# Attention over four batches: a loop on three engines, and the same bodies written out

## The chip, the cores and the metric

One core of a Trainium2 chip. The metric is the device time of one execution in microseconds (us).

## The reference

The input x has 8 batches of 512 tokens of 128 numbers. The output is x, plus attention with 16 heads of 64 over the normalised x, plus a mixture of 31 experts (three chosen for each token) with a shared expert.

```python
x = L0_attn_hidden_states
xn = _layernorm(x, axis=-1)
x = x + _L0_attn_ref(xn, Wq, Wk, Wv, Wo, rel_bias_table) + _L0_ffn_ref(xn, ...)
...
scores = jnp.einsum('bqhd,bkhd->bhqk', q, k) * scale + position_bias
probs = jax.nn.softmax(scores, axis=-1)
ctx = jnp.einsum('bhqk,bkhd->bqhd', probs, v).reshape(B, S, H * dh)
attn_output = ctx @ Wo
```

## The kernel before

The kernel gives each engine one stream of instructions, and semaphores set the order between the streams. After a prologue (normalising, the shared expert, routing) comes the attention of batches 0 and 1, written out; then the experts, which run over the core in groups of token slots (`expert_steps`, with a loop of its own on each engine); then the attention of batch 2, written out, of batches 3 to 6 in a loop, and of batch 7, written out, with `close_phase` at the end.

The attention of one batch is the function `attend`, of which PE (TensorE, L1130), DVE (VectorE, L650) and ACT (ScalarE, L836) each have their own. A batch has 64 score steps `m`: eight head pairs of eight steps each. In a step PE computes a 128 x 512 block of scores in two matmuls, a high part (L1143) and a low part (L1144); DVE adds the position bias and takes the minimum (L662, after a memset in L661); ACT takes the exponential (L847); PE turns the block (`turn_probs`, L1060), ACT copies it (L821), and PE multiplies with the values half a pair at a time (L1080). The projections of later head pairs (L987 to L989), the values of the next batch and the mixing of heads (L1091) are spread over the steps. A batch's body therefore holds work of the batch before and of the batch after, and successive bodies join without a barrier: PE waits for DVE two scores back (`shifted`), DVE for PE's score (`scored`), ACT for DVE.

In batches 3 to 6 the body is built once per engine, under a loop whose batch number `i` is a register; in the other batches `i` is a Python number. Inside the loop a semaphore is waited for against a count worked out from `i`, outside against a constant. The three loops are those of L792 (DVE), L966 (ACT) and L1246 (PE). At the loop's end each engine jumps back to the head of its body, three times for four batches.

SP loads the tokens and the shared outputs of later batches in a loop of its own (L357), and POOL (GpSimd) gathers the chosen experts' rows and adds them up in `combine` (L438), in two loops (L470, L477). For batch `i` of the loop, `combine` waits for `finish(i - 1)` on DVE (L544), which is in the second head pair of batch `i`, and then runs an addition (L456), a multiplication (L458) and three additions (L463). ACT stores a batch's output in the third head pair of the next (`store`, L882).

Of the kernel before, what the change touches and what calls it, by code (L numbers as in the profile page):

```python
# [18 lines left out]
B, S, D = 8, 512, 128  # L19
# [24 lines left out]
EARLY = 2  # L44
# [7 lines left out]
def attention_moe(nc, x, Wq, Wk, Wv, Wo, table, ws1, bs1, ws2, bs2, expert_rows, Be2, Wr, br, onehot, out):  # L52
    ctx = ExitStack()
    with ctx:
# [426 lines left out]
        def _(dve):  # L481
# [64 lines left out]
            def copy_values(i, j):  # L546
                _, bank_no, t, half = V_PLAN[j]
                dve.wait_ge(v_projected, cnt(V_COUNT * i + j + 1))
                dve.wait_ge(attended, cnt(2 * HP * i - (0 if half else HP)))
                w.tensor_copy(v[half][:, t, :], proj_bank[bank_no][:, :]).then_inc(v_ready, 1)  # L550
# [220 lines left out]
            def step(g, s, k):  # L771
                if k is not None or g < GROUPS:

                    dve.wait_ge(ye_projected, cnt(g - W_RING + 1))
                    _, numbers = nc.values_load_multi_w_load_instructions(expert_of[0:1, bass.ds(g * GROUP, GROUP - 1)], engines=[mybir.EngineType.DVE], min_val=0, max_val=E - 1)  # L775
                    for t, e in enumerate(numbers):
                        last = w.tensor_copy(we[:, s % W_RING, t, :], experts[:, bass.ds(e, 1), :].rearrange("p a w -> p (a w)"))  # L777
                    last.then_inc(we_ready, 1)
                if k is not None or g >= LAG:
                    slot = (s - LAG) % W_RING  # L780
                    dve.wait_ge(ye_projected, cnt(g - LAG + 1))
                    dve.wait_ge(ye_stored[slot], dma(k * (UNROLL // YE_RING) + (s - LAG) // YE_RING if k is not None else (g - LAG) // YE_RING))
                    w.tensor_copy(ye[:, slot, :], bank[4 + s % 2][:, :]).then_inc(ye_ready, 1)  # L783
# [5 lines left out]
            for j in range(V_BEFORE):  # L789
                copy_values(EARLY, j)  # L790
            attend(EARLY, False, True, False)
            with dve.Fori(EARLY + 1, B - 1) as i:  # L792
                attend(i, False, False, False)
            attend(B - 1, False, False, True)
            close_phase(B - 1, False)
# [2 lines left out]
        def _(act):  # L798
# [164 lines left out]

            expert_steps(act, step)
            attend(EARLY, True, False)
            with act.Fori(EARLY + 1, B - 1) as i:  # L966
                attend(i, False, False)
            attend(B - 1, False, True)
            close_phase(B - 1)
# [4 lines left out]
        def _(pe):  # L974
# [69 lines left out]
            def project_values(i, j, queries, shared, keys_):  # L1044
                _, bank_no, t, half = V_PLAN[j]
                pe.wait_ge(v_ready, cnt(V_COUNT * i + j))
                if bank_no == 0:
                    pe.wait_ge(q_low_ready, cnt(queries))
                    pe.wait_ge(shares_ready, cnt(shared))
                else:  # L1050
                    pe.wait_ge(k_ready, cnt(2 * keys_))
                product(proj_bank[bank_no][:, :], lambda x: xnT[:, x, t * P:(t + 1) * P],
                        lambda x: wv[:, x, half * S:(half + 1) * S]).then_inc(v_projected, 1)
# [189 lines left out]
            for j in range(V_BEFORE):  # L1243
                project_values(EARLY, j, EARLY * HP + 2, EARLY * HP, EARLY * HP + 1)
            attend(EARLY, True, False)
            with pe.Fori(EARLY + 1, B - 1) as i:  # L1246
                attend(i, False, False)
            attend(B - 1, False, True)
            close_phase(B - 1, True)
# [46 lines left out]
```

## Time and profile before

| | us |
|---|---|
| median of three runs | 1181.5 |
| lowest and highest run | 1169.75, 1182.33 |
| the profiled execution | 1181.33 |
| its span, from the first to the last instruction | 1179.9 |
| PE busy with matmuls | 1106.2 |
| DVE busy | 873.5 |
| ACT busy | 874.6 |
| POOL busy | 307.1 |

The rows below come from the profiled execution, and times in them are counted from the span's start. Batch 3 begins on PE at about 549 us, batch 7 at about 1046 us. PEld is TensorE's loading of weights, which runs beside its matmuls; PEldq, DVEq and ACTq are instructions of an engine's sequencer. A matmul's end in the records is modelled, so two that overlap are no contradiction.

### The profile page before, as it was taken

What the parts mean: (1) busy time and instruction counts of PE and PEld (TensorE: products, weight loads), DVE (VectorE), ACT (ScalarE), POOL (GpSimd) and SP (SyncE); (2) the same over time, 40 slices, a digit from 0 to 9 for tenths busy, and PEclk for the clock granted to TensorE, in tenths of its full rate; (3) what the DMA queues carried; (4) which work ended last, traced back from release to release, by engine and by line L of the source; (5) the groups of instructions that cost most, each with busy time, mean ns of one, the idle gap of its engine ahead of it and who ended that gap; (6) DMA issues with size and microseconds to landing.
All of it is one profiled execution on the core that took longest, in us unless ns stands there. A gap on an engine that the chain in (4) does not pass through costs nothing.

```text
span 1179.9 us, 24200 instructions
## 1 busy us (share of the span) xinstructions
PE 1106.2 (94%) x6997; PEld 790.8 (67%) x6997; DVE 873.5 (74%) x2723; ACT 874.6 (74%) x2022; POOL 307.1 (26%) x343
## 2 busy tenths in 40 slices
PE   2979999999989989999999999999999999999997
PEld 1546667777668866666777677666766677676764
DVE  5768987787735568878777777777777787778773
ACT  3747877788846667777788778876788788887885
POOL 1300677750011157770330025000700060002000
PEclk9978999999999999999999999999999999999999
DMA  6890112110267721110110002000100020000000
GB/s 218 300 342 1 40 65 89 67 41 6 78 210 206 214 82 48 50 49 8 48 28 1 3 22 55 1 2 23 55 2 1 4 66 10 1 2 21 1 1 10
DMA packets 67573, 72.90 MB, mean 62 GB/s; under 512 B 6449, under 2 KB 55376, under 8 KB 67184
## 3 DMA queue, kind: packets, MB, share of 16 engines
q1 hardware_dynamic: 36496, 35.56, 9.4%
q0 software_dynamic: 8224, 19.41, 5.4%
q10 hardware_dynamic: 22720, 16.32, 4.2%
q8 instruction: 63, 1.03, 0.4%
q14 instruction: 70, 0.57, 0.2%
HBM read 41.34 MB, written 29.93 MB: 60 GB/s over the span
## 4 chain that ended last, share of the span: by engine, by line
PE 78%; DVE 7%; issue 7%; DVEq 3%; DMA 2%; ACT 2%; SPq 0%; ACTq 0%
PE bank L1080 20%; PE bank L1060 18%; PE bank L1143 9%; PE bank L1144 9%; PE bank L1091 5%; PE bank L987 4%; PE bank L989 3%; PE bank L988 3%; DVEq L775 3%; PE bank L1067 2%; DVE ctxT L528 2%; DMA arena<-_attn_hidden_states_dram 1%; DVE arena L783 1%; DVE arena L777 1%; PE bank L1018 1%
## 5 line engine op out<-in xcount | busy, mean ns | idle before, releaser
L847 ACT ACTIVATE arena<-arena,zmin 128x512 f32<-128x512 f32 x512 | 371.6, 726 | 158.1 <-DVE zmin L662 154.0
L662 DVE CUSTOM_DVE_ANT_0 arena<-bank,strip 128x512 f32<-128x512 f32 x512 | 350.9, 688 | 105.3 <-issue 94.7
L821 ACT COPY arena<-bank 128x512 f32<-128x512 f32 x512 | 295.1, 577 | 60.7 <-PE bank L1060 57.1
L1060 PE MATMUL bank<-mirror,arena 128*128 128x128 f32 x2048 | 316.0, 277 | 12.9 <-ACT arena L821 12.9
L1060 PEld LDWEIGHTS bank<-mirror,arena 128*128 128x128 f32 x2048 | 241.8, 141 | 122.9 <-ACT arena L847 41.0
L1143 PE MATMUL bank<-keys,q_high 128*128 128x512 f32 x512 | 250.2, 489 | 15.5 <-issue 5.7
L1080 PE MATMUL bank<-arena 128*64 128x256 f32 x2048 | 250.6, 387 | 0.7 <-DVE arena L550 0.7
L1080 PEld LDWEIGHTS bank<-arena 128*64 128x64 f32 x2048 | 136.8, 137 | 104.1 <-issue 40.5
L1144 PE MATMUL bank<-keys,q_low 128*128 128x512 f32 x512 | 204.3, 399 | 0.0
L1143 PEld LDWEIGHTS bank<-keys,q_high 128*128 128x128 f32 x512 | 97.7, 191 | 44.4 <-issue 29.5
L456 POOL TENSOR_TENSOR xin_rest<-xr,xin_rest 128x512 f32<-128x512 f32 x8 | 10.3, 1284 | 431.5 <-DVE o L544 431.4
L1144 PEld LDWEIGHTS bank<-keys,q_low 128*128 128x128 f32 x512 | 98.4, 192 | 22.5 <-issue 14.4
L452 POOL DMA_INDIRECT picked<-expert_outputs,slot_b x96 | 92.9, 968 | 34.2 <-issue 29.3
L847 ACT ACTIVATION_READ_ACCUMULATOR arena<-arena,zmin 128x1 f32 x512 | 98.0, 191 | 0.0
L512 DVE TENSOR_TENSOR keys<-bank,keys 64x512 fp32r<-64x512 f32 x128 | 88.1, 689 | 10.2 <-ACT keys L814 6.4
L500 DVE SCALAR_TENSOR_TENSOR q_low<-bank,q_own 64x512 fp32r<-64x512 f32 x128 | 87.8, 686 | 3.9 <-ACT q_own L809 3.0
L661 DVE MEMSET zmin<- 128x1 f32 x512 | 30.2, 59 | 74.9 <-PE bank L1144 69.9
L814 ACT CAST keys<-bank 64x512 fp32r<-64x512 f32 x128 | 74.7, 583 | 1.9 <-PE bank L989 0.3
L1091 PE MATMUL bank<-ctxT,wo 128*128 128x512 f32 x128 | 69.5, 625 | 2.7 <-DVE ctxT L528 1.2
L415 POOL DMA_INDIRECT expert_slots<-xr,slot_of x48 | 48.5, 1011 | 79.9 <-DVE slot_of L595 65.6
L507 DVE CAST q_high<-q_own 64x512 fp32r<-64x512 f32 x128 | 62.4, 487 | 2.1
L508 DVE CAST q_high<-q_own 64x512 fp32r<-64x512 f32 x128 | 57.9, 452 | 1.7
(176 smaller groups left out, 1341.5 us busy)
## 6 DMA issues: line engine op xcount, KB each, us to landing
expert_slots<-picked SPq DMA_DIRECT2D x16, 512.0 KB, 11.4
picked<-expert_slots SPq DMA_DIRECT2D x32, 256.0 KB, 3.0
expert_outputs<-arena ACTq DMA_DIRECT2D x32, 256.0 KB, 3.2
strip<-bias_by_position SPq DMA_DIRECT2D x16, 448.0 KB, 5.7
xr<-normalised POOLq DMA_DIRECT2D x12, 256.0 KB, 3.3
arena<-in_expert_rows_dram ACTq DMA_DIRECT2D x1, 2698.5 KB, 9.6
arena<-_attn_hidden_states_dram SPq DMA_DIRECT2D x8, 256.0 KB, 8.5
normalised<-arena SPq DMA_DIRECT2D x2, 1024.0 KB, 6.0
```

Of the source, the lines that this page charges most:

```text
L452: g.indirect_dma_start(out=picked[:, t, k, :], out_offset=None, in_=expert_dram[:, :], in_offset=bass.IndirectOffsetOnAxis(ap=slot_b[:, t, ...
L500: last = w.scalar_tensor_tensor(reversed_rows(q_low[own, parity, a, :]), tiles(proj_bank[0][own, :]), -SCALE, reversed_rows(q_own[own, :]. ...
L512: w.tensor_tensor(keys[half_of(1 - a), parity, a, :], proj_bank[1][half_of(a), :], keys[half_of(a), parity, a, :].bitcast(F32), ALU.subtra ...
L662: w.tensor_tensor_reduce(out=probs[:, m % RING, :], in0=score_bank[m % 2][:, :], in1=strip[:, u, (QT - 1 - qt) * P:(QT - 1 - qt) * P + S], ...
L814: a_.copy(keys[half_of(a), parity, a, :], proj_bank[1][half_of(a), :]).then_inc(k_high_ready, 1)
L821: a_.copy(pT[:, half % 2, a, :, m % 2 * P:(m % 2 + 1) * P], turn_bank[m % 2][:, :].rearrange("p (k q) -> p k q", k=QT)).then_inc(pT_ready, 1)
L847: a_.activation(tile, tile, ACT.Exp, bias=zmin[:, k:k + 1], scale=-1.0, accum_out=psums[:, parity, qt, a:a + 1]).then_inc(exped, 1)
L1060: last = T.transpose(turn_bank[m % 2][:, kt * P:(kt + 1) * P], probs[:, m % RING, kt * P:(kt + 1) * P], mirror[:, :])
L1080: last = T.matmul(ctx_bank[half_of(a), rows], v[h * 2 // H][:, kt, h % (H // 2) * DH:(h % (H // 2) + 1) * DH], pT[:, part, a, kt, :], star ...
L1091: T.matmul(att_bank[:, :], wo[:, hp, :], ctxT[:, hp % 2, :], start=hp == 0, stop=hp == HP - 1).then_inc(mixed, 1)
L1143: T.matmul(score_bank[m % 2][:, :], q_high[:, parity, a, rows], keys[:, parity, a, :], start=True, stop=False)
L1144: T.matmul(score_bank[m % 2][:, :], q_low[:, parity, a, rows], keys[:, parity, a, :], start=False, stop=True).then_inc(scored, 1)
```

## The change

On DVE, ACT and PE the loop over batches 3 to 6 becomes a Python loop, so that the body of `attend` is written out four times with constants for `i`. The loops of SP and POOL stay as they are.

```diff
             attend(EARLY, False, True, False)
-            with dve.Fori(EARLY + 1, B - 1) as i:
+            for i in range(EARLY + 1, B - 1):
                 attend(i, False, False, False)
             attend(B - 1, False, False, True)
...
             attend(EARLY, True, False)
-            with act.Fori(EARLY + 1, B - 1) as i:
+            for i in range(EARLY + 1, B - 1):
                 attend(i, False, False)
             attend(B - 1, False, True)
...
             attend(EARLY, True, False)
-            with pe.Fori(EARLY + 1, B - 1) as i:
+            for i in range(EARLY + 1, B - 1):
                 attend(i, False, False)
             attend(B - 1, False, True)
```

## Rows read from the trace of the kernel before

**Rows 1.** Page, part 1: busy us, share of the span, instructions
```profile
PE 1106.2 (94%) x6997; PEld 790.8 (67%) x6997; DVE 873.5 (74%) x2723; ACT 874.6 (74%) x2022; POOL 307.1 (26%) x343
```

**Rows 2.** Page, part 4: chain that ended last, by engine
```profile
PE 78%; DVE 7%; issue 7%; DVEq 3%; DMA 2%; ACT 2%; SPq 0%; ACTq 0%
```

**Rows 3.** Windows, batches 3 to 6: stretch, length, busy us by engine, clock, DMA
```profile
549.60:674.18 124.58, 121.53 (x772) 85.72 (x770) 95.57 (x292) 98.95 (x228) 21.64 (x21) 1.00 0.07 19
674.18:799.20 125.02, 121.51 (x772) 85.74 (x770) 95.49 (x291) 97.91 (x225) 21.50 (x21) 1.00 0.07 19
799.20:923.64 124.44, 121.53 (x772) 85.73 (x770) 95.50 (x291) 97.92 (x225) 21.49 (x21) 1.00 0.07 19
923.64:1046.16 122.52, 121.25 (x771) 85.80 (x770) 95.32 (x291) 96.87 (x223) 21.50 (x21) 1.00 0.07 19
```

**Rows 4.** Windows, the first six head pairs of batch 4 and of batch 7
```profile
674.18:765.10 90.92, 90.71 (x578) 64.23 (x576) 71.26 (x217) 71.54 (x165) 21.50 (x21) 1.00 0.09 25
...
1046.16:1137.08 90.92, 90.72 (x578) 64.23 (x576) 71.28 (x218) 72.57 (x168) 7.90 (x5) 1.00 0.03 8
```

**Rows 5.** Waits, 549.6 to 1046.2 us: in total, times, longest
```profile
PE bank L1143 <- issue: 5.7, 3, 2.2
```

**Rows 6.** Timeline, PE's low score products around four seams: start, length
```profile
670.53 0.39 PE L1144 MATMUL bank<-keys,q_low 128*128 128x512 f32 x1
674.18 0.39 PE L1144 MATMUL bank<-keys,q_low 128*128 128x512 f32 x1
...
795.10 0.39 PE L1144 MATMUL bank<-keys,q_low 128*128 128x512 f32 x1
799.20 0.39 PE L1144 MATMUL bank<-keys,q_low 128*128 128x512 f32 x1
...
920.13 0.39 PE L1144 MATMUL bank<-keys,q_low 128*128 128x512 f32 x1
923.64 0.39 PE L1144 MATMUL bank<-keys,q_low 128*128 128x512 f32 x1
...
1044.56 0.39 PE L1144 MATMUL bank<-keys,q_low 128*128 128x512 f32 x1
1046.16 0.39 PE L1144 MATMUL bank<-keys,q_low 128*128 128x512 f32 x1
```

**Rows 7.** The loops' three lines: ns min/median/max, first and last start
```profile
L1246 PEldq COMPARE_BRANCH  x4: 83/3366/3891, 670.0 to 1044.1; - x4
...
L792 DVEq ALU_OP  x4: 40/40/40, 671.2 to 1045.2; - x4
L792 DVEq COMPARE_BRANCH  x4: 55/60/63, 671.3 to 1045.3; - x4
...
L966 ACTq COMPARE_BRANCH  x4: 40/45/54, 671.9 to 1045.9; - x4
```

**Rows 8.** DMA queues: packets, MB, share; 640:660, 669:675, 674.18:765.10 us
```profile
q8 instruction: 1, 0.02, 0.4%
...
q8 instruction: 2, 0.03, 2.4%
...
q8 instruction: 5, 0.08, 0.4%
```

**Rows 9.** Timeline, POOL's multiplication in batch 2 and in batch 4
```profile
442.46 3.03 POOL L458 TENSOR_TENSOR picked<-picked,gate_b 128x1536 f32<-128x1536 f32 x1 [0.31 <-DMA picked<-expert_outputs,slot_b]
...
702.07 2.77 POOL L458 TENSOR_TENSOR picked<-picked,gate_b 128x1536 f32<-128x1536 f32 x1
```

**Rows 10.** Timeline, DVE's casts in batches 2 and 4, its last addition
```profile
440.51 1.93 DVE L507 CAST q_high<-q_own 64x512 fp32r<-64x512 f32 x1
...
443.64 2.13 DVE L507 CAST q_high<-q_own 64x512 fp32r<-64x512 f32 x1
...
700.00 0.69 DVE L544 TENSOR_TENSOR o<-bank,xin_rest 128x512 f32<-128x512 f32 x1
...
712.04 0.41 DVE L507 CAST q_high<-q_own 64x512 fp32r<-64x512 f32 x1
```

## The prediction

> **What bounds the kernel now.** I read the page first, then the waits, then the trace of the batches that the change touches. In the page's shares TensorE has work for 94% of the span [rows 1], and the chain that ended last lies on PE for 78% of the span [rows 2]. So PE bounds the kernel on the whole, but that says nothing of a loop; for that I cut the span into the four batches 3 to 6, at the start of each batch's first low score product (L1144) [rows 3]. The clock is full there (1.00), the number of instructions per batch is the same up to lost records, and PE is busy for the same 121.5, 121.5, 121.5 and 121.3 us. The lengths are not the same: 124.58, 125.02, 124.44 and 122.52 us. The first three windows end in a jump back to the loop's head, the last one in falling out of the loop. So what differs, about 2 us a batch, is not work.
>
> Next I asked where in a batch it lies. The first 90.92 us of a batch, six of its eight head pairs, hold the same number of PE instructions with the same busy time in a batch of the loop and in batch 7, which is written out already; windows of this length over batches 3, 5 and 6, three rows more, agree to 0.01 us of PE's time [rows 4]. So inside a batch a loop costs nothing that can be seen, although its waits have to work out their counts in registers: the pace is set by PE's own matmuls, and the register instructions run beside them.
>
> What is left is the seam. In the list of waits, for the stretch of batches 3 to 6, PE stood idle in front of L1143, the first score product, three times and 5.7 us in all, with nothing that the profile shows to wait for ("issue") [rows 5]. Three is the number of jumps back. The score products on both sides of each seam give the price in full [rows 6]: from the last score of a batch to the first of the next it is 674.18 - 670.53 = 3.65, 799.20 - 795.10 = 4.10 and 923.64 - 920.13 = 3.51 us. Where no jump lies between, at the loop's exit, it is 1046.16 - 1044.56 = 1.60 us, and the entry reads the same. So a jump costs 2.05, 2.50 and 1.91 us.
>
> The branches themselves tell whose stall it is [rows 7]. PE's takes 83 ns at its shortest and 3.37 us at the median of four: three are taken, one is not. VectorE's and ScalarE's are recorded with 0.06 and 0.05 us; whether those engines stall as well can't be read from these rows, and need not be, since the change takes away all three. In the six microseconds around the first seam q8, the queue with the larger blocks of code, which I take for PE's, fetched two blocks, against one in twenty microseconds inside the batch before [rows 8]. So I read the stall as this: a jump back sends PE to fetch the head of the body again, and what it had in hand runs out first.
>
> **The change, part by part.** It removes the loops around `attend` on PE (L1246), DVE (L792) and ACT (L966), and writes their four bodies out. The bodies keep their order on each engine. The loops on SP and POOL stay.
>
> - Jumps removed: three on each of the three engines. The engines meet at every score (PE writes it, DVE shifts it, ACT takes the exponential), so their stalls lie over each other and count once: 2.05 + 2.50 + 1.91 = 6.46 us. A second reading is the difference of whole batches, 124.58 + 125.02 + 124.44 - 3 x 122.52 = 6.48 us [rows 3]. The idle time alone, 5.7 us [rows 5], leaves out that the first matmul behind a gap runs longer in the records and that the pipeline fills again; I keep it as the low bound.
> - Upper bound of the same term: could the stall also have cost time further on, or saved some? The six pairs behind a seam take 90.92 us after a jump (batch 4) and after none (batch 7) [rows 4]. Nothing is caught up and nothing lost later, so the seam's price is the whole of it.
> - Waits: the counts become constants, so the instructions that work them out go away. I cost this at nothing, by the equal 90.92 us. The cover is PE's stream of matmuls; were it gone, so that DVE set the pace, the gain would be about 0.04 us a wait, the time of one register instruction [rows 7].
> - Straight code added: three more bodies on each engine, fetched in order. In the 90.92 us of the loop's batch 4 q8 fetched five blocks, and as many in those of the written-out batch 7 [rows 8], so a body streams either way. Bound below: nothing. Bound above: a late block, priced as a seam, in the second rival.
> - SP and POOL: no instruction of theirs changes. ACT's store of the output, inside the body, gets a fixed address in place of a computed one; it lies off PE's path, and batch 7's own `store(6)` has that form within the 90.92 us. Zero.
> - A rule that speaks against the change: PE's untaken branch is 0.083 us, and DVE's and ACT's records are 0.04 to 0.06 us [rows 7]. The Trainium skill ("Advanced Engine Details and Errata", Control Flow Timing) gives a compare-and-branch about 108 ns. By that alone three jumps would be worth an estimated 0.3 us and the time would be 1181.0 us. PE's median of 3.37 us does not agree with it for taken jumps of this length.
>
> What is late next, when the seams are gone, is PE's next score at its usual 1.60 us step, as at the loop's exit. Neither DVE nor ACT holds it there, with the same work on both sides.
>
> Sum: the profiled execution took 1181.33 us (span 1179.9 and 1.4 around it), and 1181.33 - 6.46 = 1174.87, so 1174.9 us. It stands 0.2 us below the median of the three runs, 1181.5; from that median it is 1175.0.
>
> **The rivals.**
>
> *The stall is not the jump's* (4%). If only the branch's own time goes, the gain is 3 x 0.083 = 0.25 us, and the time 1181.1 us. For it: DVE's and ACT's branches are short in the records, and written-out code must be fetched as well. Against it: an exit seam of 1.60 us, with the same bodies on both sides [rows 6]. The Trainium skill's figure for a branch ("Advanced Engine Details and Errata", Control Flow Timing) belongs to this case.
>
> *Straight code comes late* (slower, 3%). If a PE block in written-out code is fetched too late, each such block costs what a seam does, 2.15 us. From four late blocks on (6.46 / 2.15 = 3) the kernel is slower than before; with all five in each of the three added bodies late it is 15 x 2.15 = 32 us, 1207 us. Against it: batch 7 reads five blocks in order and loses nothing in 90.92 us.
>
> *POOL meets DVE's casts* (slower, 3%). In batch 2, POOL's multiplication (L458, 3.03 us) lies over DVE's casts of the queries (L507), which take 1.93 and 2.13 us there, not 0.41 [rows 9, 10]. In batch 4 the same multiplication is over at 704.84 and the next casts begin at 712.04. Only if POOL slid by over 7 us against DVE would they meet, at some 1.5 + 1.7 = 3.2 us a batch: 1174.9 + 4 x 3.2 = 1187.7 us. Against it: POOL is released by DVE's L544 of the same batch, which starts 2.07 us ahead of the multiplication [rows 9, 10], so the two move together.
>
> *The kernel runs in the lower of its times* (10%). One of the three runs before took 1169.75 us, 11.75 below the median, and no view of one execution says why. If the runs after fall there, it is 1169.75 - 6.46 = 1163.3 us.
>
> **How the numbers follow.** The full seam price has 80%: 1174.9 us, its own range 1174.4 to 1176.0 (5.7 as the low bound of the gain, and 0.5 for spread). The four rivals take the other 20%. Its own range would hold 8 in 10 only if the case itself held no spread, and the runs before do spread; so the range reaches down to the lower time, 1163, and up to 1179, where about a third of the gain is left. The case without a gain and the two slower ones are outside, one in ten together. About 1% is what a measurement of this kernel can tell from no change, some 11.8 us, and the forecast is a gain of 0.55%. Faster by over 1%: the lower time, and a little for medians of few runs, 0.12. Slower by over 1%: part of the late blocks, 0.03. Within 1%: 0.85.
>
> **What would show it.** Right, if in the changed kernel the steps between score products at the seams of batches 3/4, 4/5 and 5/6 are 1.60 us; if batches 3 to 6 each take 122.5 us; if the wait of L1143 on "issue" and the three long branches are gone, and PE's busy time is the same; and if the first six pairs still take 90.92 us. Wrong, if gaps of about 2 us on "issue" stand elsewhere on PE, DVE or ACT at block fetches, or if DVE's L507 grows past 0.5 us in batches 3 to 6. A time that moves with the stretch before 420 us, which the change doesn't touch, would be neither.

## The result, and the profile after

The changed kernel takes 1176.28 us at the median of 20 runs, the kernel before 1182.41 us at the median of 20 runs on the same chip. The ratio is 0.995, with a 95% interval from 0.9928 to 0.9972: 0.5% faster, within the 1% that the prediction called no change. The forecast was 1174.9 us and a gain of 6.46 us; the medians lie 1182.41 - 1176.28 = 6.13 us apart.

The profiled execution after took 1172.24 us, span 1170.8. First its windows over batches 3 to 6, cut at the same instruction as [rows 3] (stretch, length, busy us with instructions of PE, PEld, DVE, ACT and POOL, clock, DMA share, GB/s), and, in the last row, the first six head pairs of batch 4, as in [rows 4]:

```profile
547.00:669.54 122.54, 121.26 (x771) 85.82 (x770) 95.38 (x292) 97.92 (x226) 21.64 (x21) 1.00 0.07 19
669.54:792.04 122.50, 121.21 (x771) 85.83 (x770) 95.40 (x292) 97.95 (x226) 21.46 (x21) 1.00 0.07 19
792.04:914.56 122.52, 121.25 (x771) 85.85 (x770) 95.42 (x292) 97.93 (x226) 21.46 (x21) 1.00 0.07 19
914.56:1037.08 122.52, 121.24 (x772) 85.83 (x770) 95.39 (x292) 97.94 (x226) 21.49 (x21) 1.00 0.07 19
...
669.54:760.46 90.92, 90.72 (x578) 64.24 (x576) 71.33 (x218) 72.62 (x168) 21.46 (x21) 1.00 0.09 25
```

All four batches now have the length that only the last one had, and the inside of a batch has stayed as it was: from its first score to the first of the seventh head pair batch 4 takes 90.89 us before and 90.88 after. The four together take 1037.08 - 547.00 = 490.08 us, against 1046.16 - 549.60 = 496.56 before [rows 3]: 6.48 us less. The seam itself, as the timeline of PE after shows it (start, length), is 669.54 - 667.95 = 1.59 us, where [rows 6] has 3.65:

```profile
667.95 0.39 PE L1144 MATMUL bank<-keys,q_low 128*128 128x512 f32 x1
669.54 0.39 PE L1144 MATMUL bank<-keys,q_low 128*128 128x512 f32 x1
```

Of the page after, the span, the two queues that fetch code (packets, MB, share), and the chain that ended last by engine:

```profile
span 1170.8 us, 22953 instructions
...
q8 instruction: 55, 0.90, 0.3%
q14 instruction: 51, 0.42, 0.1%
...
PE 80%; DVE 8%; issue 5%; DMA 2%; ACT 2%; DVEq 2%; SPq 1%; ACTq 0%
```

The list of waits for batches 3 to 6 has no wait of PE's L1143 on "issue" any more [rows 5], and in the chain "issue" fell from 7% to 5% [rows 2]. Written-out code is fetched less than the loop's: 55 blocks on q8 and 51 on q14, where the page before has 63 and 70.

The two profiled spans differ by 1179.9 - 1170.8 = 9.1 us, 2.6 more than these batches explain. These 2.6 us lie in stages ahead of the change: batch 0 took 1.9 us less in this execution and the experts 0.9 less (batch 2 took 0.3 more), with half-clock stretches, in which TensorE's granted clock is 0.50, at other places.

### The profile page after: what moved, and what is told of

Read it like the earlier page. It is cut to its first block, busy times and chain, and to the rows that moved or that the text cites. A ratio compares the mean times of both kernels' runs of the same rounds, so it can differ in the third digit from the quotient of the medians.

```text
span 1170.8 us, 22953 instructions
## 1 busy us (share of the span) xinstructions
PE 1102.7 (94%) x6997; PEld 789.4 (67%) x6997; DVE 872.1 (74%) x2723; ACT 874.7 (75%) x2022; POOL 307.0 (26%) x343
## 4 chain that ended last, share of the span: by engine, by line
PE 80%; DVE 8%; issue 5%; DMA 2%; ACT 2%; DVEq 2%; SPq 1%; ACTq 0%
PE bank L1080 20%; PE bank L1060 19%; PE bank L1144 9%; PE bank L1143 9%; PE bank L1091 5%; PE bank L987 4%; PE bank L989 3%; PE bank L988 3%; PE bank L1067 2%; DVE ctxT L528 2%; PE bank L1230 2%; DVEq L775 1%; PE bank L1237 1%; DMA arena<-_attn_hidden_states_dram 1%; DMA arena<-in_expert_rows_dram 1%
## 5 line engine op out<-in xcount | busy, mean ns | idle before, releaser
L662 DVE CUSTOM_DVE_ANT_0 arena<-bank,strip 128x512 f32<-128x512 f32 x512 | 350.7, 688 | 108.2 <-issue 97.7
L1143 PE MATMUL bank<-keys,q_high 128*128 128x512 f32 x512 | 250.0, 488 | 9.9 <-DVE zmin L662 4.9
L1143 PEld LDWEIGHTS bank<-keys,q_high 128*128 128x128 f32 x512 | 97.8, 191 | 37.3 <-issue 25.0
L512 DVE TENSOR_TENSOR keys<-bank,keys 64x512 fp32r<-64x512 f32 x128 | 88.1, 688 | 10.2 <-ACT keys L814 6.5
L500 DVE SCALAR_TENSOR_TENSOR q_low<-bank,q_own 64x512 fp32r<-64x512 f32 x128 | 87.8, 686 | 3.6 <-ACT q_own L809 2.7
L507 DVE CAST q_high<-q_own 64x512 fp32r<-64x512 f32 x128 | 61.9, 483 | 2.1
```

Source lines behind the costliest of these rows:

```text
L500: last = w.scalar_tensor_tensor(reversed_rows(q_low[own, parity, a, :]), tiles(proj_bank[0][own, :]), -SCALE, reversed_rows(q_own[own, :]. ...
L512: w.tensor_tensor(keys[half_of(1 - a), parity, a, :], proj_bank[1][half_of(a), :], keys[half_of(a), parity, a, :].bitcast(F32), ALU.subtra ...
L662: w.tensor_tensor_reduce(out=probs[:, m % RING, :], in0=score_bank[m % 2][:, :], in1=strip[:, u, (QT - 1 - qt) * P:(QT - 1 - qt) * P + S], ...
L1143: T.matmul(score_bank[m % 2][:, :], q_high[:, parity, a, rows], keys[:, parity, a, :], start=True, stop=False)
```

## The experiments

The measure for most of them is the stretch from PE's first low score product of batch 3 to that of batch 7, "the four batches" below: 496.56 us before, 490.08 after. Ratios are to the kernel before, from runs on the same chip.

**Which engine's jump costs?** The theory is that PE's stall is the price and the others' are covered by slack; the rival, that any engine's jump holds all three.

*Only PE written out:*

```diff
-            with pe.Fori(EARLY + 1, B - 1) as i:
+            for i in range(EARLY + 1, B - 1):
```

> PE's loop over batches 3 to 6 is written out, those of DVE and ACT stay. Measure: the stretch from PE's first low score product (L1144) of batch 3 to that of batch 7, 496.56 us before and 490.08 after the change, 6.48 apart; the step of PE over each seam is 3.65, 4.10, 3.51 us before and 1.60 after. Theory (the stall that sets the price is PE's; DVE and ACT have slack at the seam): DVE and ACT come up to 1.6 us late to a batch's first block, and catch up within two score steps, so 490.1 to 491.5 us, PE's steps 1.60, and 1175 to 1176.5 us in all beside a before of 1181.5 to 1182.5. Rival (any engine that jumps costs the whole stall, because each score needs all three): 495 to 496.5 us and 1180 to 1182 us.

*Only DVE and ACT written out* (the other two lines of the change):

```diff
-            with dve.Fori(EARLY + 1, B - 1) as i:
+            for i in range(EARLY + 1, B - 1):
...
-            with act.Fori(EARLY + 1, B - 1) as i:
+            for i in range(EARLY + 1, B - 1):
```

> The loops of DVE and ACT are written out, PE's stays. Same measure. Theory (PE's jump is the price): 496.0 to 496.6 us, PE's seam steps 3.5 to 4.1, the wait of L1143 on issue still three times and 5 to 6 us, no gain in all. Rival (the three stalls make one another longer, as their blocks of code are fetched at the same time): PE's steps shorten to 2.5 to 3.2, 493 to 495 us, 2 to 4 us faster in all.

With PE alone written out the four batches take 493.23 us, between the two expectations: neither held. The ratio is 0.9943 (0.9903 to 0.9982). Batch 3 is down to 122.53 us, but a batch that DVE and ACT begin with a jump still takes about 1 us more (123.66, 123.56 and 123.48 us). The rows are batches 3 and 4:

```profile
549.77:672.30 122.53, 121.26 (x771) 85.85 (x770) 95.41 (x292) 97.85 (x226) 21.64 (x21) 1.00 0.07 19
672.30:795.96 123.66, 121.44 (x771) 85.81 (x770) 95.47 (x292) 97.72 (x226) 21.48 (x21) 1.00 0.07 19
```

The timeline of that kernel shows where, behind the seam of batches 3 and 4 (start, length, idle before and what ended it):

```profile
674.67 0.06 DVE L661 MEMSET zmin<- 128x1 f32 x1 [2.23 <-PE bank L1144]
...
677.21 1.38 DVE L500 SCALAR_TENSOR_TENSOR q_low<-bank,q_own 64x512 fp32r<-64x512 f32 x2
...
678.74 0.52 PE L1067 MATMUL bank<-mirror,arena 128*128 128x128 f32 x3 [0.92 <-DVE q_low L500]
```

PE's first score of batch 4 is there at 672.30, but DVE, back from its jump, takes up batch 4 only at 674.67. It has made up most of that by the third step, but not all: PE's `turn_shares` (L1067) needs DVE's low queries (L500) and waits 0.92 us.

With DVE and ACT written out and PE's loop kept, nothing is gained: ratio 1.0 (0.9964 to 1.0035). PE's wait on "issue" stands as in [rows 5], and the seams step in 3.55, 3.79 and 3.85 us:

```profile
PE bank L1143 <- issue: 5.6, 3, 2.0
```

The four batches take 498.09 us there. That is 1.5 us more than before, and has a cause of its own. The last two rows are the window of batch 6 and the 3.4 us in it in which the granted clock was 0.50:

```profile
922.76:1046.88 124.12, 122.87 (x771) 86.54 (x770) 95.38 (x291) 96.86 (x223) 21.50 (x21) 0.99 0.07 19
923.20:926.60 3.40, 3.40 (x10) 1.72 (x10) 1.93 (x8) 1.29 (x3) 0.00 (x0) 0.50 0.00 0
```

The clock fell to the lower of its two levels (1.2 GHz) 0.4 us into the batch, right behind the third jump's gap, and batch 6 took 124.12 - 122.52 = 1.60 us more than in [rows 3]. The stretches of PE's gaps alone leave 498.09 - 1.60 = 496.5 us, as before.

*PE and DVE written out, and PE and ACT written out*, to tell DVE's jump from ACT's:

> PE and DVE are written out, ACT alone keeps the loop over batches 3 to 6. Measure: the stretch from PE's first low score product of batch 3 to that of batch 7: 496.57 us before, 490.07 after the change, 493.23 with PE alone written out, where 1.05 us a jump stayed, in the step from a batch's third score to its fourth. Theory (ACT's jump has slack, and DVE's is what stayed): 490.1 to 490.5 us. Rival (what stayed is ACT's): 492.5 to 493.5 us.

> PE and ACT are written out, DVE alone keeps the loop. Same measure. Theory (DVE's jump is what stayed with PE alone written out): 492.5 to 493.5 us, with the long step again between a batch's third and fourth score. Rival (ACT's is): 490.1 to 490.5 us.

With only ACT jumping, the four batches take 490.10 us: ACT comes to the seam late (its own step is 2.60 us, not 1.41), but nobody waits for it. With only DVE jumping they take 492.90 us, and what is left is (492.90 - 490.08) / 3 = 0.94 us a jump, in the step from the third score to the fourth (2.27 us in place of 1.34). The theory held in both. Ratios: 0.9932 (0.9907 to 0.9958) and 0.9956 (0.9931 to 0.9981).

**Is it a price per jump, and is it the jump?**

*Two batches in the loop's body, so one jump in place of three:*

```diff
-            with pe.Fori(EARLY + 1, B - 1) as i:
-                attend(i, False, False)
+            with pe.Fori(0, 2) as r:
+                for j in range(2):
+                    attend(r * 2 + (EARLY + 1 + j), False, False)
```

(the same on DVE and ACT)

> The loop stays on all three engines, with two batches written out in its body, so that each engine jumps back once and not three times. Same measure. Theory (a price for each jump, whatever the length of the body): the seams 3/4 and 5/6 step in 1.60 us, the seam 4/5 in 3.5 to 4.1, together 492.0 to 492.6 us, 1177 to 1178 us in all. Rival (the price is not that of the jump but of running the body from registers): all three seams alike and 494 us or more.

One batch is long, the one that ends in the jump, and the others, run with counts from registers as before, are not:

```profile
550.84:673.38 122.54, 121.27 (x772) 85.83 (x770) 95.52 (x292) 97.83 (x226) 21.45 (x21) 1.00 0.07 19
673.38:798.23 124.85, 121.53 (x772) 85.75 (x770) 95.60 (x292) 98.88 (x228) 21.46 (x21) 1.00 0.07 19
798.23:920.77 122.54, 121.28 (x771) 85.83 (x770) 95.33 (x291) 96.79 (x223) 21.48 (x21) 1.00 0.07 19
920.77:1043.31 122.54, 121.28 (x771) 85.83 (x770) 95.48 (x292) 97.83 (x226) 21.47 (x21) 1.00 0.07 19
```

So the price is one per jump, 124.85 - 122.54 = 2.31 us here, and does not depend on whether the body holds one batch or two, nor on registers. Ratio 0.9948 (0.9913 to 0.9983).

*Jumps over a few instructions at the same three places, in the changed kernel:*

```diff
             for i in range(EARLY + 1, B - 1):
+                if i > EARLY + 1:
+                    with pe.Fori(0, 2):
+                        pe.wait_ge(masks_ready, MASKS)
                 attend(i, False, False)
```

(the same on DVE and ACT)

> All is written out as after the change, and on PE, DVE and ACT a loop of two rounds with one wait that is long fulfilled stands ahead of batches 4, 5 and 6: each engine makes a taken jump at the same three places as before, over a few instructions. Theory (the price is fetching code that is no longer at hand, not the jump): PE's branch takes about 0.2 us, as it does four times in the loop over the experts before (0.215 to 0.252 us), hidden by the matmuls that are queued, so the seams step in 1.60 to 1.9 us and the stretch takes 490.1 to 491.0 us. Rival (every taken jump empties the engine's queue and costs about 2 us): 3.5 to 4.1 us a seam and 496 us.

The four batches take 490.14 us and every seam 1.60; the ratio is 0.9926 (0.9889 to 0.9963). PE's branches there, three taken and three not, in ns (min/median/max), beside the 3366 of [rows 7]:

```profile
L1254 PEldq COMPARE_BRANCH  x6: 76/147/348, 658.5 to 904.0; - x6
```

A taken jump by itself costs PE's sequencer at most 0.35 us, and its queued matmuls cover that. So the 2 us are spent on what lies behind a far jump. That this is fetching code is borne out by the two queues that carry it. The first two lines are from the page with PE alone written out, the last two from the one with DVE and ACT written out:

```profile
q8 instruction: 55, 0.90, 0.3%
q14 instruction: 70, 0.57, 0.2%
...
q8 instruction: 63, 1.03, 0.4%
q14 instruction: 51, 0.42, 0.1%
```

So q8 is PE's, which the prediction only took it to be. At each of the ten far jumps of PE in the profiles (three before, three with DVE and ACT written out, one with two bodies, three in a kernel further down) q8 begins one block 0.94 to 1.51 us after the branch has begun, and the branch ends 2.3 to 2.7 us after that. The two branches with the latest blocks (1.51 and 1.45 us) are the two longest, 3.89 and 3.97 us. At the loop's exit no block comes. Whether the length of a jump does anything beside this fetch was not tried.

*The experts' loop written out as well:*

```diff
-            with eng.Fori(0, ROUNDS) as k:
+            for k in range(ROUNDS):
```

> As after the change, with the loop over the experts' groups (L281, five rounds of six groups, four jumps) written out on all five engines. Measure: PE's step from the last score of batch 1 to the first of batch 2, which holds the experts: 104.89 us before, 104.00 after, 103.3 to 105.2 in all profiles so far. Theory (a jump whose body is still at hand costs PE's branch, 0.215 to 0.252 us against 0.083 untaken, beside work that waits for other engines): 103.3 to 105.2 us as before, and no gain. Rival (each jump of any loop costs what those of the attention did): 4 x 2.15 = 8.6 us less, 95 to 97 us.

PE's step over the experts is 101.89 us, 2.1 less than after the change, between the two expectations. Four jumps of the attention's kind would have given 8.6; PE's own branches explain at most 4 x (0.25 - 0.08) = 0.7. The rest, 1.4 us, was not tracked down. The ratio is 0.989 (0.9861 to 0.992), some 7 us better than the 0.995 of the change alone, which is more than the 2.1 us give, and that too stays open.

**Why do runs of one kernel lie 11 us apart, and what would POOL's meeting with the casts cost?** The execution of the kernel with short jumps that was profiled took 1163.43 us, its shortest. Its span is 1161.8 us, 9.0 less than the one after, and 125.45 - 116.51 = 8.9 of them are in batch 2. In batch 2 POOL combines three batches, and in the profile after its multiplication lies over the casts of head pair 1 (timeline of DVE, start and length; POOL's L458 runs from 439.57 for 2.98 us):

```profile
438.27 1.23 DVE L507 CAST q_high<-q_own 64x512 fp32r<-64x512 f32 x1
439.51 0.42 DVE L508 CAST q_high<-q_own 64x512 fp32r<-64x512 f32 x1
440.70 2.13 DVE L507 CAST q_high<-q_own 64x512 fp32r<-64x512 f32 x1
442.84 1.42 DVE L508 CAST q_high<-q_own 64x512 fp32r<-64x512 f32 x1
```

*POOL waits until the pair's casts are done*, in the three combinings of batch 2:

```diff
                 pool.wait_ge(o_ready, cnt(i))
+                if early:
+                    pool.wait_ge(q_ready, cnt(2 * (HP * EARLY + 3) + 4 * i))
+                else:
+                    pool.wait_ge(q_ready, cnt(2 * (HP * EARLY + 7)))
                 g.tensor_tensor(rest[:, :, :], xr[:, :, :], xin[:, :, :], ALU.add).then_inc(rest_added, 1)
```

> As after the change, with one more wait on POOL: for the first three batches that it combines, all of them during batch 2, its additions and multiplication start only when DVE is done with the casts of the queries (L507, L508) of head pair 1, 3 or 5. Measure: batch 2 on PE, from its first low score product to that of batch 3: 125.14 us before, 125.46 after, 116.51 in the run with short jumps, where no POOL multiplication (L458) lay over a cast to the full. Theory (the spread between runs of one kernel, and 8 to 9 us in most of them, is DVE's casts held up by POOL's multiplication in batch 2): L507 stays near 0.42 us there, batch 2 takes 116 to 118 us in the profile, and the time is 1165 to 1169 us. Rival (the batch is long because the clock falls to half in it, or for its first scores): 123 to 126 us and no gain.

Ratio 0.9876 (0.9857 to 0.9895), 1168.52 us. Its six runs lie between 1164.85 and 1170.82 us, where those after the change go from 1165.44 to 1181.55. The same casts, then POOL's addition and multiplication, and the window of batch 2 (in this kernel the casts are L511 and L512, the multiplication L462):

```profile
438.89 0.41 DVE L511 CAST q_high<-q_own 64x512 fp32r<-64x512 f32 x1
...
440.50 0.42 DVE L511 CAST q_high<-q_own 64x512 fp32r<-64x512 f32 x1
...
441.44 1.29 POOL L460 TENSOR_TENSOR xin_rest<-xr,xin_rest 128x512 f32<-128x512 f32 x1 [2.86 <-DVE q_high L512]
442.70 2.75 POOL L462 TENSOR_TENSOR picked<-picked,gate_b 128x1536 f32<-128x1536 f32 x1
...
422.20:539.65 117.45, 114.57 (x713) 81.48 (x712) 92.40 (x280) 95.08 (x219) 81.28 (x81) 0.98 0.19 50
```

POOL starts 2.86 us later, and batch 2 is 125.45 - 117.45 = 8.0 us shorter, but not all of that is the held-up casts. Both windows begin in a half-clock stretch (3.8 us of each), and the profile after has another, in head pair 3. Its row, and then the windows of head pair 3 after, before and with POOL's wait:

```profile
479.97:483.39 3.42, 3.42 (x14) 2.83 (x13) 2.24 (x7) 3.32 (x8) 2.11 (x2) 0.50 0.00 0
...
464.40:483.62 19.22, 17.26 (x96) 11.70 (x95) 16.31 (x39) 13.05 (x31) 15.38 (x13) 0.91 0.10 25
...
468.04:485.22 17.18, 15.56 (x96) 10.43 (x95) 15.61 (x39) 11.93 (x29) 14.39 (x12) 1.00 0.09 24
...
462.66:477.63 14.97, 14.92 (x97) 10.56 (x95) 11.76 (x37) 12.16 (x30) 11.95 (x12) 1.00 0.18 45
```

The casts meet POOL in the first two and not in the third. At the full clock the meeting costs 17.18 - 14.97 = 2.2 us in this pair, and 3.41 us at half of it cost at most another 1.7. The clock fell 0.2 us after the second of two waits of PE behind the held-up casts (1.23 and 0.68 us idle), and so it did in batch 2 before, there in head pair 1. So the clock can account for at most 1.7 of the 8 us, and it is itself brought down behind the meeting. In the profile of 1163.43 us no half-clock stretch touches batch 2 at all. The theory held in the time and in batch 2; of the casts some still take 0.89 to 1.42 us with POOL's wait.

*POOL held back until it meets the casts in batches 3 to 7*, the prediction's third rival made to happen:

```diff
                 pool.wait_ge(o_ready, cnt(i))
+                if not early:
+                    pool.wait_ge(q_low_ready, cnt(HP * i + 4))
                 g.tensor_tensor(rest[:, :, :], xr[:, :, :], xin[:, :, :], ALU.add).then_inc(rest_added, 1)
```

> As after the change, with POOL's block of additions and multiplication in batches 3 to 7 held back until DVE has computed the low queries in head pair 2, so that the multiplication (2.8 to 3 us) begins just as DVE's casts of that pair do. It makes the third rival of the prediction happen. Measure: batches 3 to 6 on PE, 490.07 us after. Theory (the rival's price): casts of 1.3 to 2.1 us, and 2 to 4 us a batch in head pair 2 (14.97 us after), so 498 to 506 us, and 10 to 20 us slower in all, with batch 7. Rival (DVE has the slack to take it up): casts as long, but less than 1 us a batch.

The first of the casts in batch 3 takes 2.71 us, in place of 0.42, beside POOL's multiplication, and the four batches together:

```profile
577.35 2.71 DVE L509 CAST q_high<-q_own 64x512 fp32r<-64x512 f32 x1
```

```profile
577.02 2.75 POOL L460 TENSOR_TENSOR picked<-picked,gate_b 128x1536 f32<-128x1536 f32 x1
...
539.49:1043.18 503.69, 488.68 (x3081) 343.15 (x3080) 400.01 (x1165) 392.40 (x901) 86.48 (x84) 1.00 0.07 18
```

That is (503.69 - 490.08) / 4 = 3.4 us a batch, within the theory's 2 to 4. Not one cast but four of the pair are longer, 2.71, 1.43, 0.65 and 1.41 us in batch 3, the later ones beside POOL's additions. PE then stands idle for 1.62 us before a score in each batch, and behind one of these gaps, in batch 5, the clock fell without any jump near it:

```profile
834.03 0.50 PE L1145 MATMUL bank<-keys,q_high 128*128 128x512 f32 x1 [1.62 <-DVE zmin L664]
...
834.88:838.29 3.41, 3.41 (x17) 1.60 (x16) 3.30 (x9) 2.23 (x6) 2.64 (x5) 0.50 0.03 6
```

That batch is only 0.2 us longer than the others. Ratio 1.0066 (1.004 to 1.0091): slower than before the change.

**The two gains apart, and everything written out.** The kernel before with POOL's wait alone:

> The kernel before, with its three loops, and POOL's wait for DVE's casts in batch 2 added. Theory (the two gains have nothing to do with each other): batch 2 at 116.5 to 118 us as with the wait after the change, the stretch of batches 3 to 6 at 496.4 to 496.7 us with its three jumps, and 1174 to 1176 us in all. Rival (the wait also moves what meets at the seams): batches 3 to 6 other than 496.6 us by more than 1 us.

The ratio is 0.9927 (0.9899 to 0.9954), 1174.99 us, and batch 2 takes 117.69 us. The four batches take 498.30 us, 1.7 more than expected. As in the kernel with PE's loop kept, the clock fell behind a jump. The first row is all of batch 4, the second 3.6 us of it right after the first seam:

```profile
665.74:791.81 126.07, 123.14 (x772) 86.48 (x771) 95.56 (x291) 97.90 (x225) 21.48 (x21) 0.99 0.07 19
666.00:669.60 3.60, 3.60 (x11) 1.92 (x11) 1.88 (x7) 1.29 (x3) 0.00 (x0) 0.53 0.01 2
```

Without the seam at its end (3.53 us here, 4.10 in [rows 6]) batch 4 took (126.07 - 3.53) - (125.02 - 4.10) = 1.62 us more than in [rows 3]. The rival's condition, over 1 us off, is met, but what is other than before is only the clock behind a seam; one execution can't tell whether POOL's wait had a part in that. The gains add: 0.995 for the change times 0.9927 for the wait is 0.9877, and the kernel with both has 0.9876.

With the wait, and the loops of the experts, SP and POOL written out too:

> As after the change, with POOL's wait for the casts in batch 2, and every loop of the kernel written out: the experts' on five engines, the loads on SP, the combining on POOL. Theory (only the jumps of the three long bodies cost anything): 1167 to 1170 us, as with the wait alone (1168.5), batches 3 to 6 at 490.1 us. Rival (jumps of SP and POOL hold up loads or the combining): 1160 to 1165 us.

1164.14 us, ratio 0.9824 (0.9799 to 0.9849): the fastest kernel of the study. The four batches take 490.09 us and batch 2 116.89; the step over the experts is 101.77 us, 2.2 less than with the wait alone (103.96). The theory, no gain, missed by about 3 us, and the time lies where the rival put it. But the ratios of this kernel and of the one with the wait alone lie 0.9876 - 0.9824 = 0.0052 apart, about 6 us, and 2.2 us of that are the experts'; whether jumps of SP and POOL cost anything was not tried apart and stays open.

## Why the prediction was right, and where it fell short

*The seam term, 6.46 us.* It measured 6.48 us in the profiles and 6.13 us in the medians; the four batches came out at 122.54, 122.50, 122.52 and 122.52 us, and the seam at 1.59. Nothing was caught up and nothing lost later, as the equal 90.92 us had it (the windows are cut at that length; what is equal in them is PE's 578 instructions and their busy time). The time itself, 1176.28 us, is 1.4 us above the forecast and just outside the narrow range of 1174.4 to 1176.0 that the prediction gave this case. The base of the sum was one profiled execution, 1181.33 us, 1.1 us below the median of 20 runs.

*Waits in registers, at nothing.* Confirmed by the kernel with two bodies: its batches run from registers and take 122.54 us without a jump. This holds under PE's stream of matmuls; over the experts writing out gave 2.1 us, and whether waits in registers are a part of that is not shown.

*Straight code, at nothing.* No wait of PE's matmuls stands on "issue" in batches 3 to 6, and fewer blocks are fetched. The Trainium skill ("Runtime: NRT & Kernel Launch", Instruction fetch mechanics) says that a taken branch whose target is outside the window of code at hand waits for a fetch, while straight code is fetched ahead, mostly hidden. The trace agrees on both: 1.91 to 2.50 us a far jump, with a block of q8 at each, and no such gap in 490.08 us of written-out bodies.

*The rule that spoke against the change.* The Trainium skill's 108 ns for a compare-and-branch ("Advanced Engine Details and Errata", Control Flow Timing) lies between PE's 76 ns untaken and up to 348 ns taken over a few instructions; the far jumps took thirty times as much. Used as the price of a loop it would have put the time at 1181.0 us.

*"Their stalls lie over each other and count once."* Right as a sum, but the prediction left open whether DVE and ACT stall. They do, and not alike: alone, PE's jump costs all of the price, DVE's 0.94 us, ACT's nothing. Had the change been made on PE only, the gain of 6.46 us would have been too high by 493.23 - 490.08 = 3.15 us. "Neither DVE nor ACT holds it" is right of the seam where no engine jumps, and would be wrong for DVE with a jump.

*What the sum lacked.* A jump's gap can also bring TensorE's clock down behind it. The one profile read before the prediction had no such case; of ten jumps of PE in the four profiles that have them (three before, three with DVE and ACT written out, one with two bodies, three with POOL's wait and the loops kept) two had. Where it came, it cost 1.6 us. It needs no jump: the clock also fell behind gaps of 1.23 and 1.62 us that POOL's meeting with the casts had made. As a mean that adds 2 x 1.6 / 10 = 0.3 us a jump to the price. The medians can't show it: the interval of the ratio leaves a gain of 3.3 to 8.5 us.

*The rivals.* No written-out block came late. POOL did not meet the casts in batches 3 to 6 (L507 stays at 0.412 to 0.424 us there after), and the price named for it, 3.2 us a batch, was 3.4 when it was made to happen. That the two are so close is partly chance: the prediction added up two longer casts (1.5 + 1.7), and the run has four, longer by 4.5 us together, of which 3.4 reached PE. The fourth rival, a lower time that "no view of one execution" explains, has its reason in batch 2, as far as the profiles go: whether POOL's three multiplications meet DVE's casts, and whether the clock falls there. Two profiles side by side, of a short execution and of a longer one, show it. The low runs of the kernels before and after were not profiled themselves, and what decides in one execution whether the two meet stays open.

## What to carry to other kernels

Price a loop by its seam: measure the step between the same two instructions with and without the jump, and look whether the body is so long that its head must be fetched again; two bodies per jump already buy back most of it here. A loop that several engines run has to be written out on the engine whose stream sets the pace first, but an engine with slack may still hold it a few steps on. Where the same kernel shows two times, compare the profiles of both by stage before anything else: here that was worth more than the change.

## What the runs showed of the hardware

- A far jump back kept PE's sequencer for 3.3 to 4.0 us, of which 1.9 to 2.6 reached the matmuls; a jump over a few instructions took it 0.22 to 0.35 us and cost nothing.
- After an idle gap of about 2 us on PE, in an otherwise full stream, the granted clock fell to the lower level (1.2 GHz) for 3.4 us in two cases of ten, and in the other eight it did not. It also fell behind one of five gaps of 1.62 us, with no jump there.
- POOL's multiplication of 128 x 1536 numbers (2.75 to 3.0 us) held DVE's cast from SBUF to SBUF for up to 3.03 us, in place of 0.42, and its additions of 128 x 512 for up to 1.43; DVE's score instruction (L662), which reads PSUM and SBUF, stayed at 0.684 to 0.692 us in batch 2, beside the same POOL instructions. The Trainium skill ("GPSIMD Engine Reference", Specifications) has POOL's SBUF interfaces shared with VectorE, with contention for VectorE instructions in a 2-port mode or with two SBUF inputs. L662, with one SBUF input, agrees with it; whether the casts ran in such a mode no run here shows.
